# GpSimd's norms, Bu and chunk 0's extra work at other units of a sandwich-layer kernel

### What does this kernel compute?

```python
x = x + layernorm(mixer(layernorm(x)))      # mixer: Bu, a 64-state recurrence, y = h C^T + D*u
x = x + layernorm(ffn(layernorm(x)))        # 8 experts, all of them computed for all tokens
# mixer: Bu = u B^T; h = causal convolution of Bu with powers of eigenvalues; y = h C^T + D * u
# ffn:   g, u = x Wgate[e], x Wup[e]; out = sum_e cw[e] * (silu(g) * u) Wdown[e]
#        cw = softmax(x Wr) * softmax(x Wg / 0.1), normalised over the experts
```

### What does the change do?

Steps are put at other unit numbers, in all chunks. In chunk 0, chunk 1's mean and variance of y and x1, the shifts and the residual addition are computed on VectorE, and GpSimd keeps only the power -0.5; the silus of chunk 1's own gates go to chunk 1's unit 0, and what follows from them stands one unit lower. No arithmetic of the steady chunks goes to another engine. The first lines give the moved numbers in short.

```diff
 X_AT:        norm_x 5->6, scale_x_a 8->9, scale_x_b 9->10, block_x 10->11, bu 18->19, enter 19->20
 Y_AT:        norm_y 7->8, z_a 10->11, z_b 11->12   (residual 12, stats_x1 14, norm_x1 15 as they were)
 FIN_AT:      fin_stats 12->13, fin_norm 13->18
 FIRST_X_AT:  lo_x 4->5, bu 6->7, enter 7->8, scan 7->9, leave 8->10, move_sines 9->11, fold 9->11,
              hi_w 10->12, lo_w 10->12, c 12->14, y 13->15
 SECOND_X_AT: scale_x_a 9->11, scale_x_b 10->12, block_x 12->13, bu 20->21, enter 21->22, scan 22->23,
              leave 23->24, move_sines 24->25, fold 24->25, hi_w 25->26, lo_w 26->27, c 28->29, y 29->30, block_y 30->31
-FIRST_Y_AT = {"turn_y": 14, "stats_y": 14, "norm_y": 15, "z_a": 17, "z_b": 18, "residual": 19, "stats_x1": 20, "norm_x1": 21,
-              "scale_x1_a": 24, "scale_x1_b": 25, "turn_xe": 26, "hi_xe": 27, "lo_xe": 27, "logits": 28, "softmax": 29,
-              "peak": 30, "silus": 31}
+FIRST_Y_AT = {"turn_y": 16, "stats_y": 16, "var_y": 17, "rstd_y": 18, "shift_y": 19, "z_a": 20, "z_b": 21, "own_residual": 22,
+              "stats_x1": 22, "var_x1": 23, "rstd_x1": 23, "shift_x1": 24, "scale_x1_a": 25, "scale_x1_b": 26, "turn_xe": 27,
+              "hi_xe": 28, "lo_xe": 28, "logits": 29, "softmax": 30, "peak": 31}
+SECOND_OWN_AT = {"silus": 0, "exps": 1, "products": 2, "weights": 3}
-LATE_SPLITS = (3, 4, 6, 8, 10, 12, 14, 16, 17, 18, 20, 22)
+LATE_SPLITS = (3, 4, 9, 10, 13, 14, 15, 17, 18, 19, 21, 22)
...
+            def first_var(n):
+                mean_var(stats, mv, var_eps, first_link, 3 * (n - 1)).then_inc(var_ready, 1)
+
+            def first_residual():
+                dve.wait_ge(z_ready, 2)
+                nc.vector.tensor_tensor(x1[:, 1], x_sb[:, 1], x1[:, 1], ALU.add).then_inc(x1_ready, 1)
...
             def mix_norm(c, n):
-                pool.wait_ge(stat_ready, 2 * (c - 1) + n)
-                moments(stats, mv, var_eps, norm_link, 8 * (c - 1) + 4 * (n - 1))
+                pool.wait_ge(stat_ready, 2 * (c - 2) + n)
+                moments(stats, mv, var_eps, norm_link, 8 * (c - 2) + 4 * (n - 1))
...
+                        if k == at.get("rstd_y"):
+                            early_rstd(4)
+                        if k == at.get("rstd_x1"):
+                            early_rstd(5)
```

More of the change, by code:

```diff
@@ L41 @@
 PIECES = WCOLS // F
-X_AT = {"load_x": 0, "stats_x": 4, "norm_x": 5, "scale_x_a": 8, "scale_x_b": 9, "block_x": 10, "hi_x": 16, "du": 17,
-        "lo_x": 17, "bu": 18, "enter": 19, "scan": 21, "leave": 22, "move_sines": 23, "fold": 23, "hi_w": 24, "lo_w": 25, "c": 27, "y": 28, "block_y": 30}
-Y_AT = {"stats_y": 6, "norm_y": 7, "z_a": 10, "z_b": 11, "residual": 12, "stats_x1": 14, "norm_x1": 15, "scale_x1_a": 18,
+X_AT = {"load_x": 0, "stats_x": 4, "norm_x": 6, "scale_x_a": 9, "scale_x_b": 10, "block_x": 11, "hi_x": 16, "du": 17,
+        "lo_x": 17, "bu": 19, "enter": 20, "scan": 21, "leave": 22, "move_sines": 23, "fold": 23, "hi_w": 24, "lo_w": 25,
+        "c": 27, "y": 28, "block_y": 30}
@@ L47 @@
+Y_AT = {"stats_y": 6, "norm_y": 8, "z_a": 11, "z_b": 12, "residual": 12, "stats_x1": 14, "norm_x1": 15, "scale_x1_a": 18,
         "scale_x1_b": 19, "block_xe": 20, "hi_xe": 25, "lo_xe": 26, "logits": 28, "softmax": 29, "peak": 30, "silus": 31}
-FIRST_X_AT = {"scale_x_a": 0, "scale_x_b": 1, "turn_x": 3, "hi_x": 4, "du": 4, "lo_x": 4, "bu": 6, "enter": 7, "scan": 7,
-              "leave": 8, "move_sines": 9, "fold": 9, "hi_w": 10, "lo_w": 10, "c": 12, "y": 13}
-FIRST_Y_AT = {"turn_y": 14, "stats_y": 14, "norm_y": 15, "z_a": 17, "z_b": 18, "residual": 19, "stats_x1": 20, "norm_x1": 21,
-              "scale_x1_a": 24, "scale_x1_b": 25, "turn_xe": 26, "hi_xe": 27, "lo_xe": 27, "logits": 28, "softmax": 29,
-              "peak": 30, "silus": 31}
@@ L53 @@
-SECOND_X_AT = {"stats_x": 5, "norm_x": 6, "scale_x_a": 9, "scale_x_b": 10, "block_x": 12, "hi_x": 18, "du": 19, "lo_x": 19,
-               "bu": 20, "enter": 21, "scan": 22, "leave": 23, "move_sines": 24, "fold": 24, "hi_w": 25, "lo_w": 26, "c": 28, "y": 29, "block_y": 30}
+FIRST_X_AT = {"scale_x_a": 0, "scale_x_b": 1, "turn_x": 3, "hi_x": 4, "du": 4, "lo_x": 5, "bu": 7, "enter": 8, "scan": 9,
+              "leave": 10, "move_sines": 11, "fold": 11, "hi_w": 12, "lo_w": 12, "c": 14, "y": 15}
+FIRST_Y_AT = {"turn_y": 16, "stats_y": 16, "var_y": 17, "rstd_y": 18, "shift_y": 19, "z_a": 20, "z_b": 21, "own_residual": 22,
+              "stats_x1": 22, "var_x1": 23, "rstd_x1": 23, "shift_x1": 24, "scale_x1_a": 25, "scale_x1_b": 26, "turn_xe": 27,
+              "hi_xe": 28, "lo_xe": 28, "logits": 29, "softmax": 30, "peak": 31}
@@ L55 @@
+SECOND_X_AT = {"stats_x": 5, "norm_x": 6, "scale_x_a": 11, "scale_x_b": 12, "block_x": 13, "hi_x": 18, "du": 19, "lo_x": 19,
+               "bu": 21, "enter": 22, "scan": 23, "leave": 24, "move_sines": 25, "fold": 25, "hi_w": 26, "lo_w": 27,
+               "c": 29, "y": 30, "block_y": 31}
 OWN_AT = {"exps": 0, "products": 1, "weights": 2}
 FIRST_OWN_AT = {"softmax": 1, "peak": 2, "silus": 3, "exps": 4, "products": 5, "weights": 6, "weigh": 10}
-FIN_AT = {"fin_turn": 7, "fin_stats": 12, "fin_norm": 13, "fin_a": 21, "fin_b": 22, "fin_add": 23}
+SECOND_OWN_AT = {"silus": 0, "exps": 1, "products": 2, "weights": 3}
@@ L60, in stages @@
+FIN_AT = {"fin_turn": 7, "fin_stats": 13, "fin_norm": 18, "fin_a": 21, "fin_b": 22, "fin_add": 23}
 def stages(b):
@@ L179, in build @@
         parts_ready, sines_moved = sem("parts_ready"), sem("sines_moved")
+        first_link = sem("first_link")
         act_hi_ready, act_lo_ready, du_ready = sem("act_hi_ready"), sem("act_lo_ready"), sem("du_ready")
@@ L735, in body @@
                         mix_silus(0)
+                    if c == 1 and k == SECOND_OWN_AT["silus"]:
+                        mix_silus(1)
                     for m, at in stages(c):
@@ L888, in mix_stats_y @@
                     dve.wait_ge(y_turned, 2)
-                    measure(lambda j: n_ps[:, j * P:(j + 1) * P], stats, stat_ready)
+                    measure(lambda j: n_ps[:, j * P:(j + 1) * P], stats, first_link)
                 else:
@@ L892, in mix_stats_y, with shift_y @@
                     measure(lambda j: y_tok[:, j, :], stats, stat_ready)
-            def early_shift_y():
-                dve.wait_ge(rstd_ready, 2)
+            def shift_y(c):
+                dve.wait_ge(rstd_ready, 2 + 2 * c)
                 shifts(shift, mv, rstd).then_inc(shift_ready, 1)
@@ L899, in mix_stats_x1, with shift_x1 @@
                 dve.wait_ge(x1_ready, c + 1)
-                measure(lambda j: x1[:, c % X1S, j, :], stats, stat_ready)
-            def early_shift_x1():
-                dve.wait_ge(rstd_ready, 3)
+                measure(lambda j: x1[:, c % X1S, j, :], stats, first_link if c == 1 else stat_ready)
+            def shift_x1(c):
+                dve.wait_ge(rstd_ready, 3 + 2 * c)
                 shifts(shift, mv, rstd).then_inc(x1_shift_ready, 1)
@@ L1126, in _ @@
             mix_stats_x(1)
-            early_shift_y()
+            shift_y(0)
             for j in range(NT + 1):
@@ L1144, in _ @@
             early_var(3)
-            early_shift_x1()
+            shift_x1(0)
             for j in range(NT // 2):
@@ L1164, in body @@
                         nc.vector.memset(proj_lo[NS:P, P:P + D].bitcast(f32), 0.0)
-                    own = FIRST_OWN_AT if first else OWN_AT
+                    own = FIRST_OWN_AT if first else SECOND_OWN_AT if c == 1 else OWN_AT
                     if k == own.get("softmax"):
@@ L1182, in body @@
                     for m, at in stages(c):
+                        if k == at.get("own_residual"):
+                            first_residual()
                         if k == at.get("stats_y"):
@@ L1190, in body @@
                             mix_stats_x1(m)
+                        if k == at.get("var_y"):
+                            first_var(1)
+                        if k == at.get("shift_y"):
+                            shift_y(1)
+                        if k == at.get("var_x1"):
+                            first_var(2)
+                        if k == at.get("shift_x1"):
+                            shift_x1(1)
                         if k == at.get("block_xe"):
```

### What did one profiled run look like?

How to read it: one execution, slowest core, us unless ns; L and a number is a source line. 1 busy time by engine, 2 the same in 40 slices (tenths; PEclk the granted TensorE clock), 3 DMA queues, 4 the chain that set the end, 5 groups by cost and what they waited for, 6 DMA issues and landing times.

```text
span 1169.5 us, 16860 instructions
## 1 busy us (share of the span) xinstructions
PE 1110.7 (95%) x4807; PEld 894.9 (77%) x4807; DVE 941.9 (81%) x1766; ACT 743.6 (64%) x1430; POOL 703.0 (60%) x900
## 2 busy tenths in 40 slices
PE   7999999999999999999999999999999999999997
PEld 4677777787777878777787777878777787787885
DVE  7877888797887969878797887969888797886865
ACT  6775666656666566665656666566665666666554
POOL 1595665648557575666647557475665657547454
PEclk9999999999999999999999999999999999999998
DMA  4331313213132222312213132222312223132120
GB/s 140 112 88 26 92 46 89 57 46 100 37 100 64 64 64 51 104 46 75 69 48 100 36 100 63 63 65 47 109 46 73 66 52 98 39 83 54 38 54 18
DMA packets 182332, 79.64 MB, mean 68 GB/s; under 512 B 124608, under 2 KB 160096, under 8 KB 182240
## 3 DMA queue, kind: packets, MB, share of 16 engines
q1 hardware_dynamic: 182240, 78.57, 25.4%
HBM read 59.14 MB, written 19.40 MB: 67 GB/s over the span
## 4 chain that ended last, share of the span: by engine, by line
PE 64%; POOL 21%; issue 8%; DVE 4%; ACT 2%; DMA 0%; POOLq 0%; SPq 0%; ACTq 0%; DVEq 0%
POOL hid_lo L1318 8%; PE y L363 7%; PE g L365 7%; PE g L363 7%; PE g L364 7%; PE y L365 7%; PE y L364 7%; PE u L363 6%; PE u L364 6%; PE u L365 6%; POOL acc L1325 3%; POOL x L1297 2%; DVE act_lo L856 2%; ACT hid_hi L688 2%; POOL rstd L1302 1%
## 5 line engine op out<-in xcount | busy, mean ns | idle before, releaser
L1318 POOL TENSOR_TENSOR hid_lo<-hid,hid_hi 128x512 fp32r<-128x512 f32 x255 | 335.8, 1317 | 393.8 <-ACT hid_hi L688 393.8
L682 ACT ACTIVATE gate<-g 128x512 f32<-128x512 f32 x512 | 306.0, 598 | 370.8 <-PE g L365 369.4
L1008 DVE TENSOR_TENSOR hid<-gate,u 128x512 f32<-128x512 f32 x512 | 348.7, 681 | 205.6 <-ACT gate L682 178.1
L688 ACT ACTIVATE hid_hi<-hid 128x512 fp32r<-128x512 f32 x512 | 319.9, 625 | 30.0 <-DVE hid L1008 28.2
L1014 DVE TENSOR_TENSOR hid_lo<-hid,hid_hi 128x512 fp32r<-128x512 f32 x257 | 227.2, 884 | 0.1
L363 PE MATMUL y<-hid_hi,w_hi 128*128 128x512 f32 x512 | 202.1, 395 | 25.6 <-POOL hid_lo L1318 24.0
L363 PE MATMUL u<-xe_hi,w_hi 128*128 128x512 f32 x512 | 199.8, 390 | 1.5 <-DVE hid L1008 1.5
L363 PE MATMUL g<-xe_hi,w_hi 128*128 128x512 f32 x512 | 199.9, 390 | 0.1
L365 PE MATMUL g<-xe_hi,w_lo 128*128 128x512 f32 x512 | 199.7, 390 | 0.0
L365 PE MATMUL y<-hid_hi,w_lo 128*128 128x512 f32 x512 | 199.7, 390 | 0.0
L364 PE MATMUL y<-hid_lo,w_hi 128*128 128x512 f32 x512 | 199.6, 390 | 0.0
(11 more groups left out here) (233 smaller groups left out, 1173.5 us busy)
## 6 DMA issues: line engine op xcount, KB each, us to landing
cw_b<-cw_scratch SPq DMA_DIRECT2D x128, 256.0 KB, 3.4
x_sb<-x_in SPq DMA_DIRECT2D x16, 256.0 KB, 3.1
out_scratch<-acc_t SPq DMA_DIRECT2D x60, 64.0 KB, 1.9
ffn<-out_scratch SPq DMA_DIRECT2D x15, 256.0 KB, 2.7
x_out<-o_sb SPq DMA_DIRECT2D x15, 256.0 KB, 2.2
xn_scratch<-mix_t SPq DMA_DIRECT2D x56, 64.0 KB, 2.2
feat<-xn_scratch SPq DMA_DIRECT2D x14, 256.0 KB, 2.6
y_scratch<-mix_t SPq DMA_DIRECT2D x56, 64.0 KB, 1.9
```

The source lines that it names most:

```text
L682: nc.scalar.activation(gate[:, k % 2, :], g_ps[k % 2][:], ACT.Silu).then_inc(gate_ready, 1)
L688: nc.scalar.activation(hid_hi[:, k % RING, :], hid[:, k % RING, :], ACT.Copy).then_inc(hi_ready, 1)
L1008: nc.vector.tensor_tensor(hid[:, k % RING, :], gate[:, k % 2, :], u_ps[k % 2][:], ALU.mult).then_inc(hid_ready, 1)
L1318: nc.gpsimd.tensor_tensor(hid_lo[:, k % RING, :], hid[:, k % RING, :], hid_hi[:, k % RING, :].bitcast(f32), ALU.subtract).then_inc(lo_pool, 1)
```

### How fast was the old version?

| | |
|---|---|
| time, median of 3 runs | 1171.51 us (1171.04 to 1171.69) |
| the profiled execution | 1171.38 us, its span 1169.5 us |
| TensorE busy | 1110.7 us, 95% |
| VectorE, ScalarE, GpSimd busy | 941.9, 743.6, 703.0 us |
| chain that ended last | PE 64%, POOL 21%, issue 8%, DVE 4%, ACT 2% |

### What happened to the run time?

Run time went down by 4.3%.

The changed kernel takes 1120.26 us (median of 4 runs, 1120.17 to 1121.45), the kernel before 1171.28 us (1170.18 to 1171.69) beside it: the ratio is 0.9568, with a 95% interval of 0.9552 to 0.9585. That is 51.0 us less. The prediction said 1124.0 us, 1119 to 1135.

A forecast was written before the change was run, and what follows sets the result against it. TensorE, busy 95% of the span, was taken as the bound; 44 us from 13 steady chunks, 1 us from chunk 14 and 2.5 us from chunk 0 gave 1171.5 - 47.5 = 1124.0 us, range 1119 to 1135 us.

The forecast's parts named there:

- steady waits on GpSimd's hid_lo: TensorE's waits in steady chunks: 24.0 us, 28 times, as hid_lo follows an addition and a norm; all should go.
- The sum of the steady chunks: Gain from removing two hid_lo waits, one act_lo wait and their restarts in 13 steady chunks: 13 x 3.4 = 44 us.
- Its own first figure: Steady chunk: 66.9 us of matmuls against a router matmul period of 70.44 us, so about 3.5 us lost.
- Chunk 14: The chunk after the 13 steady ones: one hid_lo wait to remove, 1 us of gain.
- The term that was mis-sized: Chunk 0: hid_lo wait of 2.7 us and one act_lo wait go, VectorE gets more work; 2.5 us counted.
- Bu's wait on act_lo: TensorE ahead of Bu waits 1.15 us on average for VectorE's act_lo; one unit more, 2.04 us, covers it.
- The step on the first norm's lateness: GpSimd between two hid_lo: without the addition 4.7 us of work in 4.08 us, so hid_lo only 0.6 us late.
- The free lateness: hid_lo at least 1.8 us late, TensorE waiting 0.9 us in the mean: about 1 us of lateness costs nothing.
- The slower case: Steps one unit later miss DMA trips or consumers: new wait of about 4 us in 14 chunks, 1180 us; slower 0.03.

### Why was the prediction right?

The prediction named as the cause that TensorE bounds the kernel and loses its time in steady waits on GpSimd's hid_lo, made by norms that stand behind an addition, and on VectorE's act_lo. This is the main cause of the 51.0 us: in the kernel before TensorE waited 28 times on hid_lo (24.0 us) and 14 times on act_lo (16.1 us), in the changed one once on each (0.6 and 0.4 us), and a steady chunk takes 66.91 us instead of 70.43. With the first norm alone put back behind its addition the changed kernel took 1134.1 us instead of 1120.3, with the last norm alone put back behind an addition and the residual addition 1135.3 us: 13.9 and 15.0 us, or 1.05 us for each wait of 0.8 us with its restart.

The sum of the steady chunks was 13 x 3.4 = 44 us by the prediction and 45.8 us measured, 3.52 us a chunk. Its own first figure, the period of 70.44 us less 32 units and 7 matmuls, had said 3.5; the rounding down lost 1.6 us. Chunk 14 was given 1 us and gave 1.07. No new wait came up in a steady chunk: its 66.91 us are the 66.9 us of its matmuls. (The busy share alone wouldn't show this: the records of neighbouring matmuls overlap, so a gap of 0.2 us leaves TensorE busy all the time.)

The term that was mis-sized is chunk 0, counted as 2.5 us because VectorE gets more work there; it gave 4.55 us in the two traces, and this with the rounding makes up the 3.5 us by which 1124.0 us missed 1120.3. In chunk 0 the long wait on hid_lo (2.74 us) became one of 0.61 us, the act_lo wait of 1.37 us went, and so did one of 1.35 us on VectorE's hid that the prediction didn't count; a new one of 0.38 us on act_lo came at the Bu of chunk 1. The long wait also had a second price that the prediction left out: behind it TensorE ran at a granted clock of 0.50, 1.2 GHz, for 2.8 us, with matmuls 0.43 us apart instead of 0.23, about 1.4 us more for the first seven. These terms come to more than 4.55 us, so some of it was lost again in chunk 0; where stays open. With only the steady chunks changed, the kernel took 1123.9 us, so by the medians chunk 0's part is worth 3.6 us; chunk 0 came out up to 1.5 us apart in traces with the same instructions in it, so this term is known no better.

One step was right in its outcome and wrong in what it credits. The prediction took Bu's wait on act_lo (1.15 us) as a wait of its own that a place one unit lower would cover. It does: with Bu's move alone the kernel before took 1153.3 us, 18.2 us less. But with the norms moved, putting Bu back cost 5.2 us only, 0.35 us a chunk. VectorE's act_lo took 1.77 us in the kernel before because it fell between two late instructions of GpSimd, and 0.68 us once the last norm had gone elsewhere. With that norm alone back it took 1.79 us again; with the first norm alone back it stayed at 0.68 us. So the moves of Bu and of the last norm share about 13 us: put back one at a time, the parts cost 13.9 (first norm), 15.0 (last norm), 5.2 (Bu) and 3.6 us (chunk 0), 37.7 us together, and with Bu's 18.2 us in place of the 5.2 the sum is 50.7 us, nearly the 51.0 measured. The other moved steps (the second norm, the scalings, the transposes) were not put back by themselves, so their share is not shown; the sum leaves them little. The prediction's sum was safe from this, as it took all waits away at once.

The step on the first norm's lateness (without the addition ahead of it hid_lo comes 0.6 us late, and about 1 us of lateness costs nothing) held in kind: the changed kernel's hid_lo behind that norm comes 0.3 us late, and nothing waits. The free lateness was put too high: with the first norm alone back, hid_lo came 1.8 us late and the chunk took 1.05 us longer, so about 0.75 us were free. What the step didn't see is that the early place costs something by itself: with the first norm at its old unit and the addition moved behind the next hid_lo, 0.31 us of the 1.05 us a chunk remained. VectorE's statistics were not there, the norm began 0.6 us late, and hid_lo came 1.05 us late, which leaves 0.3 us beyond the free 0.75.

The slower case, steps one unit later that miss their DMA trips or consumers, did not come: the steady chunks have no wait on a load, and the period is the 66.9 us of the matmuls.

### What carries over to other kernels?

When one engine is the bound and each iteration loses time to short waits, compare the iteration's period with the sum of its matmuls, and on the engine it waits for add up what stands between two of its deliveries: here 5.9 us of GpSimd in 4.1 us of TensorE's. Spread what needn't come at a fixed place over other intervals before touching the arithmetic. Before giving each wait a share of the gain, see whether a waited-for instruction has its usual length, as one that is too long has its cause on another engine, and its wait may go with that cause.

### What did the runs show of the hardware?

VectorE's and GpSimd's tensor_tensor with both inputs in SBUF take turns. VectorE's act_lo took 0.68 us in the changed kernel and 1.77 us, all 14 times, in the kernel before. In the chunk shown for it a GpSimd addition had begun before it, and it ended 0.5 us after that addition; GpSimd's own instructions grew from 1.29 to 1.74 us in turn. VectorE's hid, with one input in PSUM, stayed at 0.68 us beside GpSimd's hid_lo. The Trainium skill, SBUF — State Buffer, section Who interferes with whom, says that a VectorE instruction with two SBUF inputs contends with a GpSimd instruction that reads SBUF, that the shared port pair works as an exclusive lock, and that one with at most one SBUF input outside the two-port modes doesn't contend. The traces agree, with these numbers.

Tiny instructions pay this too. The statistics' arithmetic that went to VectorE in chunk 0, on 4 or 8 elements a partition, in the changed kernel's timeline:

```profile
72.76 1.25 DVE L796 TENSOR_TENSOR mv<-stats 128x8 f32<-128x8 f32 x1
...
74.12 1.16 DVE L801 TENSOR_TENSOR mv<-mv,pair_mean 128x8 f32<-128x8 f32 x1
...
75.39 1.15 DVE L807 SCALAR_TENSOR_TENSOR var_eps<-mv,var_eps 128x4 f32<-128x4 f32 x1
...
88.33 0.16 DVE L796 TENSOR_TENSOR mv<-stats 128x8 f32<-128x8 f32 x1
```

The first three take 1.15 to 1.25 us each while GpSimd is at work on its 512 elements, and the last 0.16 us when it isn't. The two between them (L797 at 73.93 us, L802 at 75.20) start as one GpSimd instruction ends and the next begins, and take 0.15 us.

A wait costs the stream more than its length in the profile: with the last norm back, 0.79 us of idle time made the chunk 1.06 us longer. Most of the difference is in the counting, as idle time starts at the end of the matmul's record, 0.39 us after its start, and a running stream starts the next after 0.227: 615.27 to 616.44 us is 0.94 us more than that. The matmul behind the wait, 0.47 us long, is also followed 0.31 us later instead of 0.23.

A wait of 2.74 us in chunk 0 of the kernel before had the granted clock at half behind it (busy us and instructions of PE, PEld, DVE, ACT and POOL, then the clock, which is the 0.50, DMA share and GB/s). TensorE had stood still since 89.60 us; from 91.50 to 92.00 the granted clock was 0.80, and from 92.34, when it started again, to 95.10 it was 0.50:

```profile
93.00:94.00 1.00, 1.00 (x4) 0.81 (x3) 0.21 (x1) 0.00 (x0) 1.00 (x2) 0.50 0.00 0
```

In the changed kernel, whose longest wait in chunk 0 is 1.44 us, the clock stays at 1.00 through that stretch:

```profile
50.00:104.00 54.00, 50.84 (x220) 39.30 (x219) 50.39 (x81) 38.49 (x75) 42.30 (x31) 1.00 0.26 79
```
